# A long convolution by transform: spectral products on one engine, in larger operations

### What is the reference?

```python
def s4d(x, log_dt, A_re, A_im, C_re, C_im, D_skip):
    Bb, L, D = x.shape
    ...
    K = 2.0 * jnp.einsum('dn,dnl->dl', dC, powers).real
    n = 2 * L
    Kf = jnp.fft.rfft(K, n=n, axis=-1)
    xf = jnp.fft.rfft(x, n=n, axis=1)
    y = jnp.fft.irfft(xf * Kf.T[None], n=n, axis=1)[:, :L]
    return y + x * D_skip
```

### What does the change do?

- GpSimd does nothing in the stage any more. VectorE takes sums and differences (into `sd` and `ksd`, four instructions), multiplies them all with one instruction of 2048 elements (`straight`) and two of 1024 (`crossed`), and joins them in two of 1024.
- The low part of block q is formed by VectorE in block q + 1, between the joins and the final sums; the last one follows the last block (`low`).
- ScalarE may overwrite `es` once the sums and differences of the block before are done (`used`, now counted by those four instructions).
- TensorE waits in the inverse half for the low part of each block where it first uses it (`ld`, f + 1) in place of one wait for all four; the wait stands in every output.
- The skip product is done by VectorE, 512 elements ahead of each output's wait, in place of GpSimd's one instruction of 4096.

The arithmetic is the same but for its order on engines. The products' room moves: `ab` gets memory of its own (in place of `tp`), all products lie in `idle`.

```diff
--- before.py
+++ after.py
@@ -2677,15 +2677,16 @@
         tab = st.sb("tab", [P, 2, 2, 2, 2, FB, P], BF16)
         free = K.XNT.rearrange("p c n -> p (c n)")
         es = free[:, 0:4 * W2].rearrange("p (x n) -> p x n", x=4)
-        su, di = (free[:, x * W2:(x + 2) * W2].rearrange("p (x n) -> p x n", x=2) for x in (4, 6))
-        ks, ksu, kdi = st.sb("ks", [P, 2, 2, D]), st.sb("ksu", [P, 2, D]), st.sb("kdi", [P, 2, D])
-        tp = st.sb("tp", [P, 4, W2])
-        tq, ab = (idle[:].rearrange("p t d -> p (t d)")[:, x * 4 * W2:(x + 1) * 4 * W2].rearrange("p (j w) -> p j w", j=4)
-                  for x in range(2))
+        sd = free[:, 4 * W2:8 * W2].rearrange("p (x n) -> p x n", x=4)
+        ks, ksd = st.sb("ks", [P, 2, 2, D]), st.sb("ksd", [P, 4, D])
+        ab = st.sb("ab", [P, 4, W2])
+        products = idle[:].rearrange("p t d -> p (t d)")[:, 0:8 * W2].rearrange("p (x j w) -> p x j w", x=2, j=4)
+        straight, crossed = products[:, 0, :, :], products[:, 1, :, :]
         drow = st.sb("drow", [P, D])
         px, pk, py = st.ps("x", [P, 4, N]), st.ps("k", [P, 2, N]), st.ps("y", [P, 2, N])
         tl = [st.sem(f"table{j}") for j in range(2)]
-        loaded, hi, lo, xd, ev, used, pd, qd = (st.sem(x) for x in ("loaded", "hi", "lo", "xd", "ev", "used", "pd", "qd"))
+        loaded, hi, lo, xd, ev, used = (st.sem(x) for x in ("loaded", "hi", "lo", "xd", "ev", "used"))
+        multiplied, joined = st.sem("multiplied"), st.sem("joined")
         abd, hd, ld, skipped, bd, ba = (st.sem(x) for x in ("abd", "hd", "ld", "skipped", "bd", "ba"))
         NBK = 6
 
@@ -2695,13 +2696,6 @@
 
         def both(x):
             return x.rearrange("p x (b d) -> p x b d", b=B)
-
-        def times(eng, out, x, k, done):
-
-            eng.tensor_tensor(both(out[:, 0:2, :]), both(x), spectrum(k[:]), ALU.mult).then_inc(done, 1)
-            for y in range(2):
-                eng.tensor_tensor(both(out[:, 2 + y:3 + y, :]), both(x[:, y:y + 1, :]), spectrum(k[:, 1 - y:2 - y, :]),
-                                  ALU.mult).then_inc(done, 1)
 
         with st.block() as block:
             @block.sync
@@ -2739,13 +2733,13 @@
                                         last = pe.matmul(out, tab[:, j, w, odd, cs, m, :], ops[o][:, odd * FB + m],
                                                          start=m == 0 and x == 0, stop=m == FB - 1 and x == 2)
                             last.then_inc(xd, 1)
-                pe.wait_ge(ld, FB)
                 with pe.Fori(0, FB // 2, 1) as i:
                     for j in range(2):
                         pe.wait_ge(tl[j], (i + 1) * 16 + 16 * (FB // 2))
                         for odd in range(2):
                             pe.wait_ge(ba, (i * 2 + j) * 2 + odd + 1)
                             for f in range(FB):
+                                pe.wait_ge(ld, f + 1)
                                 for cs in range(2):
                                     for x, (w, o) in enumerate(parts):
                                         last = pe.matmul(py[:, odd, :], tab[:, j, w, odd, cs, f, :],
@@ -2758,7 +2752,6 @@
                 act.copy(uh[:], U[:]).then_inc(hi, 1)
                 act.copy(kh[:], KN[:]).then_inc(hi, 1)
                 act.sem_inc(ev, NBK)
-                act.sem_inc(used, 2)
 
                 def high(q):
                     act.wait_ge(abd, 2 * (q + 1))
@@ -2767,8 +2760,8 @@
                 for q in range(FB):
                     for n in range(NBK):
                         act.wait_ge(xd, q * NBK + n + 1)
-                        if n == 0:
-                            act.wait_ge(used, 2 * q + 2)
+                        if q and n == 0:
+                            act.wait_ge(used, 4 * q)
                         if n < 4:
                             act.copy(es[:, n, :], px[:, n, :]).then_inc(ev, 1)
                         else:
@@ -2777,56 +2770,48 @@
                             high(q - 1)
                 high(FB - 1)
 
-            @block.gpsimd
-            def _(pool):
-                def step(sem, n):
-                    pool.wait_ge(sem, n)
-
-                for q in range(FB):
-                    step(ev, (q + 2) * NBK)
-                    if q:
-                        step(abd, 2 * q)
-                    pool.tensor_tensor(di, es[:, 0:2, :], es[:, 2:4, :], ALU.subtract).then_inc(qd, 1)
-                    pool.tensor_tensor(kdi[:], ks[:, 0, :, :], ks[:, 1, :, :], ALU.subtract).then_inc(qd, 1)
-                    step(qd, 7 * q + 2)
-                    pool.sem_inc(used, 1)
-                    times(pool, tq, di, kdi, qd)
-                    step(qd, 7 * q + 5)
-                    pool.tensor_tensor(tq[:, 0, :], tq[:, 0, :], tq[:, 1, :], ALU.subtract).then_inc(qd, 1)
-                    pool.tensor_tensor(tq[:, 2, :], tq[:, 2, :], tq[:, 3, :], ALU.add).then_inc(qd, 1)
-                pool.wait_ge(loaded, 16)
-                pool.wait_ge(lo, 2)
-                pool.wait_ge(qd, 7 * FB)
-                pool.tensor_tensor(U[:], U[:], drow[:].rearrange("p (a d) -> p a d", a=1).to_broadcast([P, TT, D]),
-                                   ALU.mult).then_inc(skipped, 1)
-
             @block.vector
             def _(dve):
+                def low(q):
+                    dve.wait_ge(hd, q + 1)
+                    dve.tensor_tensor(L[:, q, :, :], ab[:], H[:, q, :, :], ALU.subtract).then_inc(ld, 1)
+
                 dve.sem_inc(ba, 2)
                 for n, (l, h, x) in enumerate(((ul, uh, U), (kl, kh, KN))):
                     dve.wait_ge(hi, n + 1)
                     dve.tensor_tensor(l[:], x[:], h[:], ALU.subtract).then_inc(lo, 1)
                 for q in range(FB):
                     dve.wait_ge(ev, (q + 2) * NBK)
-                    dve.tensor_tensor(su, es[:, 0:2, :], es[:, 2:4, :], ALU.add).then_inc(pd, 1)
-                    dve.tensor_tensor(ksu[:], ks[:, 0, :, :], ks[:, 1, :, :], ALU.add).then_inc(pd, 1)
-                    dve.wait_ge(pd, 7 * q + 2)
-                    dve.sem_inc(used, 1)
-                    times(dve, tp, su, ksu, pd)
-                    dve.wait_ge(pd, 7 * q + 5)
-                    dve.tensor_tensor(tp[:, 0, :], tp[:, 0, :], tp[:, 1, :], ALU.subtract).then_inc(pd, 1)
-                    dve.tensor_tensor(tp[:, 2, :], tp[:, 2, :], tp[:, 3, :], ALU.add).then_inc(pd, 1)
-                    dve.wait_ge(pd, 7 * q + 7)
-                    dve.wait_ge(qd, 7 * q + 7)
-                    dve.tensor_tensor(ab[:, 0:2, :], tp[:, 0:4:2, :], tq[:, 0:4:2, :], ALU.add).then_inc(abd, 1)
-                    dve.tensor_tensor(ab[:, 2:4, :], tp[:, 0:4:2, :], tq[:, 0:4:2, :], ALU.subtract).then_inc(abd, 1)
-                    dve.wait_ge(hd, q + 1)
-                    dve.tensor_tensor(L[:, q, :, :], ab[:], H[:, q, :, :], ALU.subtract).then_inc(ld, 1)
-                dve.wait_ge(skipped, 1)
+                    if q:
+                        dve.wait_ge(multiplied, 3 * q)
+                    for x, op in enumerate((ALU.add, ALU.subtract)):
+                        dve.tensor_tensor(sd[:, 2 * x:2 * x + 2, :], es[:, 0:2, :], es[:, 2:4, :], op).then_inc(used, 1)
+                        dve.tensor_tensor(ksd[:, 2 * x:2 * x + 2, :], ks[:, 0, :, :], ks[:, 1, :, :], op).then_inc(used, 1)
+                    dve.wait_ge(used, 4 * q + 4)
+                    if q:
+                        dve.wait_ge(abd, 2 * q)
+                    dve.tensor_tensor(both(straight), both(sd), spectrum(ksd[:]), ALU.mult).then_inc(multiplied, 1)
+                    for y in range(2):
+                        dve.tensor_tensor(both(crossed[:, y:4:2, :]), both(sd[:, y:4:2, :]), spectrum(ksd[:, 1 - y:4:2, :]),
+                                          ALU.mult).then_inc(multiplied, 1)
+                    dve.wait_ge(multiplied, 3 * q + 3)
+                    for part, op in ((straight, ALU.subtract), (crossed, ALU.add)):
+                        dve.tensor_tensor(part[:, 0:4:2, :], part[:, 0:4:2, :], part[:, 1:4:2, :], op).then_inc(joined, 1)
+                    if q:
+                        low(q - 1)
+                        dve.wait_ge(ld, q)
+                    dve.wait_ge(joined, 2 * q + 2)
+                    for x, op in enumerate((ALU.add, ALU.subtract)):
+                        dve.tensor_tensor(ab[:, 2 * x:2 * x + 2, :], products[:, :, 0, :], products[:, :, 2, :], op).then_inc(abd, 1)
+                low(FB - 1)
+                dve.wait_ge(loaded, 16)
+                skip = drow[:].rearrange("p (a d) -> p a d", a=1).to_broadcast([P, B, D])
                 for m in range(FB):
                     for odd in range(2):
+                        u = U[:].rearrange("p (b t) d -> p b t d", b=B)[:, :, odd * FB + m, :]
+                        dve.tensor_tensor(u, u, skip, ALU.mult).then_inc(skipped, 1)
+                        dve.wait_ge(skipped, 2 * m + odd + 1)
                         dve.wait_ge(bd, 2 * m + odd + 1)
```

(2 more changed lines are left out.)

### What did one profiled run look like?

The page is one execution under the profiler, slowest core; times in us unless marked ns, Lnnn a source line. Parts: engine busy times, 40 slices in busy tenths (PEclk is TensorE's granted clock), DMA queues, the critical chain, the costliest instruction groups (busy, mean ns, idle before and its releaser), DMA issues. The chain is left out here.

```text
span 2667.6 us, 39071 instructions
## 1 busy us (share of the span) xinstructions
PE 2004.0 (75%) x14341; PEld 1036.0 (39%) x14401; DVE 1620.7 (61%) x2986; ACT 1080.7 (41%) x1890; POOL 840.8 (32%) x1016
## 2 busy tenths in 40 slices
PE   6688888888479987789999834887456593289991
PEld 3333334323232234233333312443232263268991
DVE  3767763486348864778888447994683405366442
ACT  3277774143113434477777622222210312144330
POOL 3122320243214441666465202322171000412225
PEclk9689997898679998799999976778678797589996
DMA  5100001000100002000000041000110200343113
GB/s 183 55 23 22 25 14 30 0 1 2 34 0 1 1 12 119 33 32 27 34 27 35 30 150 55 2 2 3 52 47 32 69 0 5 118 155 127 49 45 102
DMA packets 79900, 117.12 MB, mean 44 GB/s; under 512 B 17815, under 2 KB 57763, under 8 KB 78181
## 3 DMA queue, kind: packets, MB, share of 16 engines
q1 hardware_dynamic: 71125, 102.72, 11.3%
q0 software_dynamic: 3664, 9.32, 1.2%
q10 hardware_dynamic: 4928, 2.62, 0.4%
HBM read 80.23 MB, written 34.14 MB: 43 GB/s over the span
## 5 line engine op out<-in xcount | busy, mean ns | idle before, releaser
L1181 DVE TENSOR_REDUCE a_mx<-a_SM 128x2 f32<-128x1024 f32 x256 | 299.8, 1217 | 66.6 <-PE a_SM L1054 66.3
L1164 ACT ACTIVATE a_P<-a_ST 128x512 f32<-128x512 f32 x512 | 292.7, 598 | 106.1 <-PE a_ST L1080 105.0
L876 ACT ACTIVATE a_P<-a_ST,a_scale 128x512 f32<-128x512 f32 (+3 forms) x384 | 206.7, 589 | 86.8 <-PE a_ST L788 85.1
L891 DVE TENSOR_REDUCE a_mx<-a_SM 128x2 f32<-128x1024 f32 (+1 forms) x192 | 176.4, 952 | 68.4 <-PE a_SM L753 37.6
L1080 PE MATMUL a_ST<-a_Q,a_K 98*128 98x512 bf16 (+1 forms) x456 | 168.1, 392 | 28.2 <-DMA a_Q<-a_MS 15.3
L1099 PE MATMUL a_OP<-a_P,a_V 128*32 128x256 f32 (+1 forms) x1792 | 157.9, 424 | 10.1 <-ACT a_P L1164 6.5
L723 POOL TENSOR_SCALAR_AFFINE_SELECT a_P<-a_P 128x128 f32<-128x128 f32 (+1 forms) x256 | 77.7, 308 | 245.3 <-ACT a_P L876 244.1
L3193 POOL CAST work<-work 128x512 bf16<-128x512 f32 x92 | 74.0, 844 | 208.5 <-PE experts_py L3282 194.1
L788 PE MATMUL a_ST<-a_Q,a_K 50*128 50x512 bf16 (+3 forms) x384 | 119.2, 359 | 24.7 <-ACT a_P L876 24.3
L3362 DVE TENSOR_TENSOR experts_hl<-work 128x512 bf16<-128x512 f32 x92 | 83.8, 969 | 80.8 <-POOL work L3193 80.8
L3266 PE MATMUL experts_ph<-experts_x,experts_w1h 128*128 128x256 bf16 x736 | 127.1, 276 | 3.4 <-DVE experts_x L3356 1.7
(11 more groups left out here) (586 smaller groups left out, 4588.9 us busy)
## 6 DMA issues: line engine op xcount, KB each, us to landing
work<-L_ffn_W SPq DMA_DIRECT2D x16, 1024.0 KB, 6.0
conv_tab<-dft_tables SPq DMA_DIRECT2D x8, 1024.0 KB, 4.9
bias_hankel<-bias_rows SPq DMA_DIRECT2D x16, 448.0 KB, 5.9
a_K<-a_k_parts SPq DMA_DIRECT2D x96, 64.0 KB
a_Q<-a_q_parts SPq DMA_DIRECT2D x96, 64.0 KB
expert_rows<-zeros SPq DMA_DIRECT2D x1, 5888.0 KB, 22.9
experts_x<-expert_rows SPq DMA_DIRECT2D x23, 256.0 KB, 2.9
expert_results<-params SPq DMA_DIRECT2D x23, 256.0 KB, 2.2
```

The source lines that it names most:

```text
L876: act.activation(Pr[:, s % 2, u, j, c0:N], ST[:, u, c0:N], ACT.Exp, scale=kscale[:, 0:1]).then_inc(exp_done, 1)
L891: dve.tensor_reduce(mx[:, g % 2, qt, k0 // N, :], SM[:, c % 2, :, 0:kn], AX.X, ALU.max).then_inc(mx_read, 1)
L1164: act.activation(Pr[:, s % 2, u, j, :], ST[:, (4 * s + x) % 2, :], ACT.Exp, scale=scale).then_inc(exp_done, 1)
L1181: dve.tensor_reduce(mx[:, g % 2, qt, k0 // N, :], SM[:, c % 2, :, :], AX.X, ALU.max).then_inc(mx_read, 1)
```

### How long did it take before?

| | us |
|---|---|
| median of 3 runs | 2668.6 |
| lowest, highest | 2663.5, 2671.62 |
| span of the profiled execution, first to last instruction | 2667.6 |
| convolution, first transfer to last addition | 1894.7 to 2062.7 |
| VectorE busy in the whole span | 1620.7 |
| GpSimd busy in the whole span | 840.8 |

### Did it help?

Run time went down by 1.0%.

| | before | after |
|---|---|---|
| median, us | 2666.96 (4 runs) | 2637.77 (4 runs) |
| lowest, highest | 2663.5, 2671.62 | 2635.89, 2644.78 |
| ratio | | 0.9899, 95% interval 0.9879 to 0.9920 |
| span of the profiled execution | 2667.6 | 2637.0 |

The kernel is faster by 1.0%, 29 us. Since the whole program scatters by several microseconds from run to run, most of what follows is read from the stage alone, cut in each trace at four marks: ScalarE's first instruction, VectorE's first sum of the first block, the end of the last low part, the end of the last addition. I call the three lengths start, chain and tail.

The account below looks back on a forecast made before the run. The stage was taken as bounded by a VectorE/GpSimd chain over four blocks, then TensorE alone. Gains of 23.1 (chain) and 3.9 (early inverse start) make 27.0 us: span 2640.6, plus 1.0 gives 2641.6 us, range 2634 to 2650.

Parts of the forecast that it names:

- Lone durations: One block on VectorE alone: sums, products, joins, low part and final sums at undisturbed durations, together 15.24 us.
- Rival B: VectorE's two wide products run at half rate on strided, broadcast operands: 18.4 us more, 2660.0 in all; chance 0.04.
- GpSimd as the cause: VectorE's long durations come from GpSimd beside it; four blocks without GpSimd give 14.6 us, the old skip product 8.5.
- Rival C: VectorE's operations on these tiles are themselves long: 33.6 us a block instead of 15.24, kernel slower at 2715; chance 0.03.
- Between blocks: VectorE idles 2.98 us, three times, while ScalarE does the high part and two spectrum copies.
- Low part one block later: Moving VectorE's low part into the next block costs 1.0 us a block by itself, 3 us in all.
- Pieces of the inverse half: TensorE does 18 matmuls of the first output before the last low part: a gain of 3.9 us.
- Rival A: TensorE's early start of the inverse half brings nothing; only 23.1 us gained, 2645.5; chance 0.04.
- The clock: TensorE's half-clock matmuls after standing still cost 1.5 us, as before; bounds a gain or loss of 1.5.
- Rival D: TensorE stays at half clock through the inverse half: 35.3 us more, 2676.9; chance 0.01.
- Instruction overlap: VectorE's next instruction starts 0.08 us before the last ends; without that, 2.5 us more, 2644.1.
- Rival E: Some unseen cost of about 20 us leaves the kernel's change within the noise; chance 0.04.

Follow-up runs that it names:

- 4 x 1024: Changed kernel with four GpSimd additions of 1024 elements in the second block, on memory nobody else uses there: chain 79.96 us against 71.47.
- copies first: Changed kernel with ScalarE's two spectrum copies ahead of the high part of the block before: median 2635.51 us, ratio 0.9853 to the kernel before.
- low part in place: Changed kernel with the low part back in its own block, right behind the final sums: chain 68.6 us against 71.5, stage 139.0 against 140.5.

### Why was the prediction right?

2641.6 was forecast with 2634 to 2650, 2637.77 measured. The mechanism was the one forecast, and both parts of the gain came in at their sizes. Step by step:

- *Lone durations.* 3.63 + 4.62 + 2.38 + 2.24 + 2.37 = 15.24 us a block; measured from 1953.62 back to 1935.53, less the 2.94 idle, 15.15. Rival B (dear broadcast products) would have shown in 2.29 and 2.35; it did not.
- *GpSimd as the cause.* The step on which most hung. The trace of before could not separate "GpSimd reads" from "these tiles"; the first block's lone 1.23 us pointed the way. Shown by the runs: moved away, 8.5 us come back; put beside on foreign memory, 8.5 go again; writing only, none. The half miss among them was my price for many short instructions, not the cause. Where the prediction has the exclusion last a whole instruction, the Trainium skill, page "SBUF — State Buffer", section "Who interferes with whom", says this of instructions in a two-port mode and calls the shared ports an exclusive lock in general. For two-input instructions it is the run with 4 x 1024 that shows it: each of the four cost VectorE 2.04 to 2.15 us at once. Rival C is out.
- *Between blocks.* 2.98 us forecast, 2.94 measured, and 0.44 when the copies go first.
- *Chain.* A gain of 23.1 forecast, 95.02 - 71.47 = 23.55 measured.
- *Low part one block later.* Forecast to cost 3 us; put back it gives 2.9 in the chain. The tail of that trace was 1.4 us longer, by its clock, which moves as much without this edit.
- *Pieces of the inverse half.* 3.9 forecast, 44.04 - 39.97 = 4.07 measured, and 4.08 with the early start undone. Rival A is out.
- *The clock.* The same 1.5 us as before was assumed. Slow matmuls behind the last low part were about seven again, so it held here, by luck more than by reason: in the other traces in which it had fallen the clock took from 2.54 to 5.86 us to return (1986.39 to 1991.05, 4.66 us, in "copies first"), and the tails of the versions in pieces scatter from 39.9 to 41.4 us. The bound of 1.5 either way was about the right one to give. Rival D, a clock that stays low, did not come in any trace; its 35.3 us are 167 x 0.214 = 35.7 by its own figures.
- *Added waits, skip products.* Nothing forecast. An output period of 5.18 us before and after shows nothing for either.
- *Instruction overlap.* The timeline goes on starting the next instruction 0.08 to 0.09 us before the last has ended (1935.53 + 1.23 against 1936.67), and seven more instructions in a block cost 0.48 us. The prediction estimated 2.5 us more by the rule of the Trainium skill, page "VectorE: DVE Perf Modes", section "The DRAIN you can't avoid"; it left out what the section says besides, that a next operation which is not held starts earlier. These rows show the earlier start.

The stage adds up to 27.5 us, half a microsecond over the sum. The other 1.7 us of the measured 29.2 are within the scatter of code that is the same: in the 13 traces, all with that code unchanged, the stage began between 1890.6 and 1905.9 us. The 3.8 us between forecast and median are 0.5 of the stage, that scatter, and the 1.6 by which the median of before fell with its fourth run. Rival E, a gain within the noise, is out too: the interval ends at 0.9920.

### What carries over to other kernels?

Before splitting elementwise work between VectorE and GpSimd, look at the durations of the same instruction with and without the other beside it. Here both read two operands from SBUF and the times added up, 21.6 us a block where VectorE alone took 18.1; and GpSimd's share was the slower one (8.83 us for a lone product of 4096 elements, where VectorE's took 4.43). Price a moved step by what it sits beside at both places: the low part filled a wait, and moved out of it cost 1.0 us a block net, as the wait did not go with it. When one engine's chain ends a stage and another's work follows, the larger gain may be in splitting the follower's work by its inputs, and the banks and tables to do that are often those that the stage has just finished with.

### What did the hardware show that was not expected?

- GpSimd's hold on VectorE follows the elements of its instruction, 2.07 us per 1000 with two operands read from SBUF (8.5 us for 4096; 2.1 for 1024), and adds to one VectorE instruction of any length. Many short instructions hold it far less than they last: 16 of 256 elements ran for 22 us and cost 4.4, at most 0.42 us on each VectorE instruction beside them.
- The granted clock came back 2.5 to 5.9 us after TensorE's start behind the last low part: 2.92 in the changed kernel, 4.66 in "copies first", 5.86 in "low part in place", and 2.54, 4.21, 4.65 and 5.10 in four versions with the changed kernel's own tail. What decides it, these runs do not separate. A gain of 1 us in the tail can't be told from it by one trace.
- The same code ahead of the stage took up to 15 us longer in one execution than in another, with a granted clock of 0.86 instead of 0.91 in the stretch 300 to 600 us of the slower one.
